# An attention and mixture-of-experts layer: shared halves added to the output by adding stores, gate weights in two pieces, down weights of every block by cast loads

**Profile.** How to read it: one execution, slowest core, us unless ns; L and a number is a source line. 1 busy time by engine, 2 the same in 40 slices (tenths; PEclk the granted TensorE clock), 3 DMA queues, 4 the chain that set the end, 5 groups by cost and what they waited for, 6 DMA issues and landing times.

```text
span 1738.9 us, 28943 instructions; the slowest of 8 cores (1703.8 to 1738.9 us)
## 1 busy us (share of the span) xinstructions
PE 1451.5 (83%) x8457; PEld 743.0 (43%) x8457; DVE 645.0 (37%) x1355; ACT 458.1 (26%) x892; POOL 630.3 (36%) x556
## 2 busy tenths in 40 slices
PE   6899999943889899796289938898999988899995
PEld 4566666521334344342044414344444444444442
DVE  3355554423889899321064301111121211112211
ACT  2365566520212122100010102222222222222221
POOL 4475556400022022100000204455565555455552
PEclk9999999967899999998589969999999999999998
DMA  9788887999174264999979984856465774655222
GB/s 195 145 114 139 138 139 127 135 183 247 48 147 78 70 147 78 175 194 152 149 156 135 129 155 158 245 108 181 110 176 112 188 222 92 158 124 83 31 32 37
DMA packets 70140, 236.21 MB, mean 136 GB/s; under 512 B 36974, under 2 KB 37230, under 8 KB 61552
## 3 DMA queue, kind: packets, MB, share of 16 engines
q0 software_dynamic: 53440, 174.47, 57.8%
q1 hardware_dynamic: 16560, 59.89, 10.7%
HBM read 594.13 MB, written 100.27 MB: 399 GB/s over the span
## 4 chain that ended last, share of the span: by engine, by line
PE 45%; DMA 30%; DVE 9%; issue 4%; another core or an unknown queue 4%; DVEq 3%; POOL 1%; ACT 1%; ACTq 0%; SPq 0%; POOLq 0%
PE pb L250 42%; DMA arena<-out 7%; DVE arena L1235 6%; DMA out<-arena 5%; DMA xn2d<-arena 4%; DMA arena<-gub,arena 4%; DMA arena<-wv 3%; DMA arena<-xn2d,arena 3%; DVEq L1234 3%; DMA arena<-sdn 2%; DMA arena<-edn,arena 2%; DVE arena L1460 1%; PE pb L561 1%; ACT arena L1004 1%
## 5 line engine op out<-in xcount | busy, mean ns | idle before, releaser
L250 PE MATMUL pb<-arena 128*128 128x512 bf16 (+6 forms) x7332 | 1400.4, 350 | 230.8 <-DVE arena L1476 70.7
L250 PEld LDWEIGHTS pb<-arena 128*128 128x128 bf16 (+3 forms) x7332 | 672.0, 101 | 895.9 <-issue 363.2
L1486 DVE TENSOR_TENSOR arena<-pb,arena 128x256 bf16<-128x256 f32 x234 | 91.2, 401 | 494.4 <-ACT arena L1004 472.9
L1235 DVE SCALAR_TENSOR_TENSOR arena<-arena 128x1024 bf16<-128x1024 f32 x144 | 202.0, 1403 | 33.8 <-DMA arena<-out 22.0
L1004 ACT ACTIVATE arena<-pb 128x256 bf16<-128x256 f32 x234 | 82.2, 366 | 349.8 <-PE pb L250 187.6
L780 POOL DMA_INDIRECT arena<-gub,arena x114 | 114.5, 1004 | 154.0 <-PE pb L250 116.4
L978 ACT ACTIVATE arena<-pb 128x512 bf16<-128x512 f32 x88 | 52.6, 597 | 444.6 <-PE pb L250 362.4
L789 POOL DMA_INDIRECT arena<-edn,arena x114 | 112.8, 990 | 85.8 <-PE pb L250 63.6
L874 ACT ACTIVATE arena<-pb,arena 128x256 bf16<-128x256 f32 x256 | 123.6, 567 | 62.3 <-PE pb L250 55.0
L747 POOL TENSOR_TENSOR arena<-arena 128x1024 f32<-128x1024 f32 x16 | 44.9, 2806 | 249.2 <-ACT arena L993 201.1
L704 POOL DMA_DIRECT2D gub<-egu x56 | 29.3, 525 | 247.2 <-PE pb L250 247.2
(11 more groups left out here) (146 smaller groups left out, 575.2 us busy)
## 6 DMA issues: line engine op xcount, KB each, us to landing
gub<-egu POOLq DMA_DIRECT2D x56, 704.0 KB, 16.8
out<-arena SPq DMA_DIRECT2D x48, 512.0 KB, 12.2
arena<-out SPq DMA_DIRECT2D x32, 512.0 KB, 14.2
dnb<-edn POOLq DMA_DIRECT2D x14, 704.0 KB, 20.1
arena<-x SPq DMA_DIRECT2D x16, 512.0 KB, 9.8
arena<-sgu POOLq DMA_DIRECT2D x3, 2048.0 KB, 25.8
arena<-gwb SPq DMA_DIRECT2D x1, 4608.0 KB, 20.0
xn2d<-arena SPq DMA_DIRECT2D x16, 256.0 KB, 22.2
```

The source lines that it names most:

```text
L250: return pe.matmul(o, a, b, start=first, stop=last, skip_group_check=True)
L1235: i = dve.scalar_tensor_tensor(bf(JUNK, C), f32(TP[t % 4], C), 1.0, f32(GWB + 4096 * e, C), ALU.mult, ALU.mult, accum_out=lg[:, t, e:e + 1])
L1486: dve.tensor_tensor(bf(HR[t % 2] + 512 * g, n), PB[bank][:, n:2 * n], bf(SGR[q % 2], n), ALU.mult).then_inc(sig, 1)
```

**Old kernel.**

| | before |
|---|---|
| time, median of 3 runs | 1778.55 us (1746.29 to 1812.51) |
| profiled execution, time | 1740.44 us |
| profiled execution, span of the slowest core | 1738.9 us |
| PE, DVE, ACT, POOL busy | 83%, 37%, 26%, 36% of the span |
| software queue q0 | 174.47 MB, 57.8% of 16 engines' span |
| hardware queue q1 | 59.89 MB, 10.7% |
| chain that ended last | PE 45%, DMA 30%, DVE 9% |

**Reference program.**

```python
# L0_attn_x: (8, 2048, 1024); one sequence per core
x = x + attention(layernorm(x))         # chunked softmax attention, scores scaled per position, Wout, bout
n = layernorm(x)                        # flattened to tokens
scores = softmax(n @ gate_w.T)          # 8 experts
_, topk_ids = top_k(scores, 2)
w = scores * in_topk
gu = einsum('nh,eih->nei', n, experts_gate_up)          # 2 * 1408 rows for each expert
h = silu(gu[..., :1408]) * gu[..., 1408:]
out = einsum('neh,ne->nh', einsum('nei,ehi->neh', h, experts_down), w)   # chosen experts alone matter
shared = (silu(n @ shared_gate_w.T) * (n @ shared_up_w.T)) @ shared_down_w.T   # 2816 wide
out = out + sigmoid(n @ shared_expert_gate_w.T) * shared
x = x + out
```

**Modification.** The output of each shared half is scaled by ScalarE into buffers of its own (`YS`) and added to `out` in DRAM by stores that add, issued by GpSimd. The loads of `out` in the second half, VectorE's addition there and GpSimd's addition in the first are gone. The router's gate weights come in a piece of three rows during attention and one of six after it, the shared gate's row first. The second half's up weights are split after 5 of 11 columns instead of 7. The first half of the down weights is no longer turned to bf16 in DRAM; both halves come by three indexed cast loads each, for every block. There are 56 slices to turn instead of 70, and they are issued in other places: 14 in attention, 36 in the first shared half and 6 in the second.

```diff
@@ -85,8 +85,9 @@
 HSH = XA[0]
 SG = [XN[0], XN[0] + 1024]
 JUNK = XN[0] + 2048
-GWB = B0 + REG - 36864
+GWB = B0 + 20480
 TP = [XR[0] + 4096 * i for i in range(6)]
+YS = [[TP[4], TP[5], B0 + 57344, B0 + 61440], TP[0:4]]
 
 SUMS = T8
 IDX = JUNK
@@ -128,8 +129,8 @@
 CF_N = 221
 
 PIECE = [(0, 8192), (8192, 8192), (16384, 6144)]
-DOWN1 = [(5632, 2048), (7680, 2048), (9728, 1536)]
-NCONV = 70
+DOWN = [(5632 * o + lo, n) for o in range(2) for lo, n in ((0, 2048), (2048, 2048), (4096, 1536))]
+NCONV = 56
 
 
 def build_nc():
@@ -151,7 +152,6 @@
     d_out = nc.dram_tensor("out", [T + 128, C], F32, kind="ExternalOutput")
     d_xn2 = nc.dram_tensor("xn2d", [T, C], BF16, kind="Internal")
     d_gub = nc.dram_tensor("gub", [(E - 1) * 128, 22528], BF16, kind="Internal")
-    d_dnb = nc.dram_tensor("dnb", [(E - 1) * 128, 5632], BF16, kind="Internal")
 
     AR = nc.alloc_sbuf_tensor("arena", [128, END], U8)
     PB = [nc.alloc_psum_tensor(f"pb{i}", [128, 512], F32) for i in range(8)]
...
@@ -454,7 +454,7 @@
                         if g == 0 and h == 0:
                             pe.wait_ge(sa_in[0 if c < 4 else 1 if c < 8 else 2], 16)
                         if g == 0 and h == 1:
-                            pe.wait_ge(sb_in[0 if c < 7 else 1], 16)
+                            pe.wait_ge(sb_in[0 if c < 5 else 1], 16)
                         for w in range(2):
                             bank = 2 * (c % 2) + w
                             sig = into(bank, "gu", h, g, c, w)
...
@@ -619,38 +619,24 @@
                     xn2_st[t % 2], 16)
                 if t + 10 < NT:
                     x_load(t + 10)
+                if t == 13:
+                    filled(sp, "v", 7, 3)
+                    filled(sp, "s", 6, 7, 1)
+                    sp.dma_start(f32(GWB, 3 * C), d_gw[:, 0:3 * C]).then_inc(gw_in[0], 16)
             filled(sp, "w", 7, 3)
+            filled(sp, "av", 7, 7)
             sp.wait_ge(bout_done, NT)
-            sp.dma_start(f32(GWB, 9 * C), d_gw[:]).then_inc(gw_in, 16)
+            sp.dma_start(f32(GWB + 12288, 6 * C), d_gw[:, 3 * C:9 * C]).then_inc(gw_in[1], 16)
             for i in range(10):
                 sp.wait_ge(x2_st[i], 16 * (2 if i < 6 else 1))
             for i in range(2):
                 filled(sp, "xn2T", 7, i)
                 sp.wait_ge(xn2_st[i], 16 * 8)
-
-            def tile_in(half, t):
+            for t in range(NT):
+                if t >= 4:
+                    sp.wait_ge(rt_done, t - 3)
                 sp.dma_start(f32(TP[t % 4], C), out3[t * 128:t * 128 + 128, :]).then_inc(
-                    t_in[half][t % 4], 16)
-
-            for half in range(2):
-                for t in range(4):
-                    if half == 1:
-                        sp.wait_ge(o_st[0][t], 16 * 4)
-                    tile_in(half, t)
-                for t in range(NT):
-                    if half == 0:
-                        sp.wait_ge(o1_done, t + 1)
-                    else:
-                        emptied(sp, "d", 1, t // 4, t % 4, 0)
-                        emptied(sp, "d", 1, t // 4, t % 4, 1)
-                    sp.dma_start(out3[t * 128:t * 128 + 128, :], f32(TP[t % 4], C)).then_inc(
-                        o_st[half][t % 4], 16)
-                    for u in ([] if t % 4 == 0 else [t - 1] if t % 4 < 3 else [t - 1, t]):
-                        if u + 4 < NT:
-                            sp.wait_ge(o_st[half][u % 4], 16 * (u // 4 + 1))
-                            tile_in(half, u + 4)
-            for i in range(4):
-                sp.wait_ge(o_st[1][i], 16 * 4)
+                    t_in[t % 4], 16)
 
         @block.gpsimd
         def _(pool):
@@ -697,15 +683,11 @@
                 for _ in range(count):
                     if turned[0] == NCONV:
                         return
-                    e, q = divmod(turned[0], 10)
+                    e, q = divmod(turned[0], 8)
                     turned[0] += 1
-                    r = (e + 1) * 128 + (16 * q if q < 8 else 64 * (q - 8))
-                    if q < 8:
-                        pool.dma_start(d_gub[r - 128:r - 112, :], d_egu[r:r + 16, :]).then_inc(
-                            cv[e + 1], 16)
-                    else:
-                        pool.dma_start(d_dnb[r - 128:r - 64, :], d_edn[r:r + 64, 0:5632]).then_inc(
-                            cv[e + 1], 16)
+                    r = (e + 1) * 128 + 16 * q
+                    pool.dma_start(d_gub[r - 128:r - 112, :], d_egu[r:r + 16, :]).then_inc(
+                        cv[e + 1], 16)
 
             norm1(0)
             pool.wait_ge(bo_in, 16)
@@ -719,7 +701,7 @@
                     for which in range(2):
                         for i in range(4):
                             square(n + 1, which, i)
-                            if n >= 0 and i < 2:
+                            if n >= 0 and i < 1:
                                 to_bf16(1)
                 if n == 6:
                     for i in range(6, 10):
@@ -737,17 +719,31 @@
             pool.wait_ge(ln2_done, NT)
             pool.dma_start(bf(A0 + S_DN + 20480, 1024), d_sdn[:, 10240:11264]).then_inc(
                 sa_in[4], 16)
-            pool.dma_start(bf(B0, 14336), d_sgu[:, 22528:36864]).then_inc(sb_in[0], 16)
-
-            for t in range(NT):
+            pool.dma_start(bf(B0, 10240), d_sgu[:, 22528:32768]).then_inc(sb_in[0], 16)
+
+            def shared_out(h, t):
+
                 for o in range(2):
-                    emptied(pool, "d", 0, t // 4, t % 4, o)
-                pool.wait_ge(rt_done, t + 1)
-                x = f32(TP[t % 4], C)
-                pool.tensor_tensor(x, x, f32(TP[4 + t % 2], C), ALU.add).then_inc(o1_done, 1)
-                if t % 4 < 3:
+                    emptied(pool, "d", h, t // 4, t % 4, o)
+                if h == 0:
+                    pool.wait_ge(t_in[t % 4], 16 * (t // 4 + 1))
+                else:
+                    pool.wait_ge(y_st[0][t % 4], 16 * 4)
+                pool.dma_start(out3[t * 128:t * 128 + 128, :], f32(YS[h][t % 4], C),
+                               accum_op=ALU.add).then_inc(y_st[h][t % 4], 16)
+
+            for i in range(10):
+                pool.wait_ge(x2_st[i], 16 * (2 if i < 6 else 1))
+            for g in range(4):
+                for c in range(2, 11):
+                    filled(pool, "gu", 0, g, c, 1)
                     to_bf16(1)
-            pool.dma_start(bf(B0 + 7 * S_UP, 8192), d_sgu[:, 36864:45056]).then_inc(sb_in[1], 16)
+                for j in range(4):
+                    shared_out(0, 4 * g + j)
+            pool.wait_ge(rt_done, NT)
+            pool.dma_start(bf(B0 + 5 * S_UP, 12288), d_sgu[:, 32768:45056]).then_inc(sb_in[1], 16)
+            for i in range(2, 4):
+                pool.wait_ge(y_st[0][i], 16 * 4)
             pool.dma_start(bf(B0 + S_DN, 11264), d_sdn[:, 11264:22528]).then_inc(sb_in[2], 16)
             filled(pool, "gu", 0, 3, 10, 1)
             for j in range(3):
@@ -757,10 +753,13 @@
             for o in range(2):
                 pool.dma_start(bf(A0 + S_DN + 11264 * o, 5632),
                                d_edn[0:128, 5632 * o:5632 * o + 5632]).then_inc(e0_in[3 + o], 16)
-            for g in range(1, 4):
-                for c in range(1, 11, 2):
-                    filled(pool, "gu", 1, g, c, 1)
-                    to_bf16(2)
+            for g in range(4):
+                if g > 0:
+                    for c in range(1, 10):
+                        filled(pool, "gu", 1, g, c, 1)
+                        to_bf16(1)
+                for j in range(4):
+                    shared_out(1, 4 * g + j)
             to_bf16(NCONV)
 
             def gather(t):
@@ -780,12 +779,8 @@
                     pool.indirect_dma_start(
                         bf(to + 2 * lo, n), None, d_gub[:], off, element_offset=lo,
                         bounds_check=last_row, oob_is_err=False).then_inc(pc[j], 16)
-                elif j == 3:
-                    pool.indirect_dma_start(
-                        bf(to + S_DN, 5632), None, d_dnb[:], off,
-                        bounds_check=last_row, oob_is_err=False).then_inc(pc[j], 16)
                 else:
-                    lo, n = DOWN1[j - 4]
+                    lo, n = DOWN[j - 3]
                     pool.indirect_dma_start(
                         bf(to + S_DN + 2 * lo, n), None, d_edn[:], off,
                         element_offset=128 * 11264 + lo,
@@ -796,7 +791,7 @@
                     emptied(pool, "rd", t, o)
                 if t == 0:
                     for i in range(4):
-                        pool.wait_ge(o_st[1][i], 16 * 4)
+                        pool.wait_ge(y_st[1][i], 16 * 4)
                 else:
                     pool.wait_ge(sc_done[(t - 1) % 2], 16 * ((t - 1) // 2 + 1))
                 pool.indirect_dma_start(
@@ -814,7 +809,7 @@
             for t in range(3):
                 gather(t)
             for e in range(1, E):
-                pool.wait_ge(cv[e], 16 * 10)
```

(78 more changed lines are left out.)

**Outcome.** Run time went up by 2.2%.

The changed kernel takes 1791.8 us (median of 10 runs) where the kernel before takes 1773.39 us beside it. The ratio is 1.022, with a 95% interval from 1.0147 to 1.0292. In a second measurement it was 1.0277 (1.0192 to 1.0362). The change makes the kernel slower; whether by more than 2% neither interval settles. Some executions are lengthened on one die whatever the kernel; the medians in us hold them, the ratios leave them out, and that is why the ratio is larger than the quotient of the medians (1.010).

A forecast was written before the change was run, and what follows sets the result against it. VectorE was taken to bound the first shared half, and TensorE's wait for VectorE's addition and `out` read-backs the second; 40 + 15 + 20 - 5 - 10 = 60 us saved of 1778.55, plus about 10 for clock: 1708 us, range 1650 to 1770.

The forecast's parts named there:

- the routed charge of 10 us: Routed part: reading the first half of the down weights as f32, twice the bytes, was charged 10 us.
- about 10 us for the clock: Whole kernel: about 10 us saved for the clock, which falls in stalls.
- 40 us from the second half: Second shared half: round trip through `out` and VectorE's additions removed, 40 us saved after keeping 30 us as a stall.
- 15 us from the seam to the routed part: Seam before the routed part: conversions no longer stand ahead of the first gathers, 15 us saved.
- 20 us from the end of attention: End of attention: conversions there fall from 28 to 14, shortening its wait and the store wait ahead, 20 us saved.
- less 5 us: First shared half: more conversions and adding stores, queued stores may hold ScalarE; nothing gained, 5 us charged.
- The wait of 29.7 us: End of attention: a wait in the kernel before, expected to shorten with 14 conversions instead of 28.
- the prediction kept 30 us: Seam between the halves: new stall of 30 us, `pick_two` and late up weights waiting behind queued adding stores.
- the crowded first half: First shared half: 36 conversions instead of 12, about 310 us of DMA against 228 us of matmul.
- the stall behind the adding stores at the seam: Seam between the halves: `pick_two` and late up weights wait behind queued adding stores, a new stall of 30 us.
- the wait for VectorE's addition: Second shared half: TensorE's 70.7 us wait for VectorE's addition, most of it expected to go.
- The way given for a slower end: Adding stores stuck behind conversions stall each first-half group by 20 us, the seam 50 more: 1815 us; slower 0.08.

**Why the kernel became slower, and where the prediction went wrong.**

**The main cause.** The prediction was 1708 us, faster than the kernel before; measured were 1791.8 us, at a ratio of 1.022. The change raised the indexed weight loads that GpSimd issues for each routed block but the first from seven to nine. On cores 0 to 3 this lengthened the waits between the engines, and the slowest core is one of these: the routed part grew from 683 to 781 us on core 2. With the same f32 bytes but five loads per block the kernel took 1737.6 us, against 1801.09 us with nine on the same chip, and the waits that no instruction of the core ended were gone from all cores (0 to 10 us, from 171 to 321 us on cores 0 to 3). With nine loads of which the first three brought their weights as bf16, half the bytes, the kernel was slow all the same, at 1.0368 (1.0255 to 1.048) of the kernel before. What follows the count without overlap is the time that TensorE waits for VectorE on cores 0 to 3, from 1060 to 1690 us: 42 to 64 us in the four profiles with nine loads, 19 to 40 us in the three with seven, 0 to 10 us with five. VectorE and GpSimd in each other's way is not enough of an explanation: ScalarE has the largest share of these waits on core 2 (200.0 us), and cores 4 to 7 issue the same loads and have 0 to 26 us in all.

The median routed stretch on each die, worked out as the span less the start of the first indexed load of up weights, in us:

| per block | cores 0 to 3 | cores 4 to 7 |
|---|---|---|
| 7 loads, first half bf16 (kernel before) | 684 | 670 |
| 7 loads, first half bf16 (rest of the change kept) | 702 | 674 |
| 9 loads, first half bf16 | 751 | 693 |
| 7 loads, all f32 | 714 to 727 (estimate, see below) | 704 |
| 9 loads, all f32 (the change) | 765 | 721 |
| 9 loads, all f32 (profiled again) | 761 | 714 |
| 5 loads, all f32 | 705 | 700 |

The estimate is the median span of cores 0 to 3 in nine runs, 1731 to 1744 us, less the start at 1017 us of the profiled run; that run was the longest of its ten, and its own four cores gave 710, 704, 755 and 753 us. Two loads more than seven cost about 35 to 50 us on cores 0 to 3 and 10 to 19 us on cores 4 to 7. The bytes cost about 20 to 30 us on cores 4 to 7, and 10 to 14 us at nine loads on cores 0 to 3. The time follows cores 0 to 3, and there the count is the larger part. From seven loads to five the stretch of cores 0 to 3 shrinks less, by some 10 to 20 us at the same bytes. The 18 us between the first two rows stay unexplained.

**The step that failed: the routed charge of 10 us.** The prediction charged 10 us for reading f32, from the 9.3 us that TensorE waited for such loads before, and said that GpSimd, busy 55.62 of 100 us, could hold two more issues per block. Measured, the routed part grew by 98 us on core 2, almost ten times the charge, and by 81 us in the median of cores 0 to 3. The charge was for the bytes alone, and the two further loads stood in the sum at nothing. GpSimd's share did stay moderate, at 437.86 of 780 us. What the share doesn't show is where the issues lie: three behind one output half, three behind the other, then up weights and the adding store, nearly without a gap. Beside such a run a copy on VectorE of core 2 started 5.7 us after the turns that it waited for; on core 7 it was 0.7 us. The warning stood in the kernel before as well: on core 2 ScalarE had 109.0 us of waits that no instruction of the core released. The prediction doesn't weigh it.

**The clock.** Of the 98 us, 46 are matmul time: TensorE was busy 656.6 us for 610.6 with the same instructions. Its granted clock in the stretch fell from 0.98 to 0.93 of 2.4 GHz, so in parts of it TensorE ran at 1.2 GHz, a granted clock of 0.50. On core 2 there are 26 such parts ahead of the last blocks (up to 1774 us), 22 of them right at a wait of TensorE for VectorE; before the change there were five, all at waits for weights. The other 52 us are idle time. The prediction credited about 10 us for the clock, for stalls that go, and charged nothing for it in this part. Both terms come back in part together: with five loads TensorE was 620.2 us busy at 0.95, and idle 81 us of 701.

**The bytes were also mis-sized.** On cores 4 to 7, where hardly any wait lacks a releaser, f32 instead of bf16 for half of the down weights cost about 20 to 30 us, not 10. On core 7 TensorE's wait for down weights went from 21.4 to 42.9 us. With five loads it was 44.5 us on core 2.

**The gains ahead of the routed part were half of what was forecast.** The sum had 40 us from the second half, 15 us from the seam to the routed part and 20 us from the end of attention, less 5 us: 70 us. The routed part starts 35 us earlier (median of the cores, 1011 for 1046 us), 42 us on core 2. Attention's end gave 4 to 9 us instead of 20: the first product of the shared half came at 396.9 us instead of 405.4 on core 2. The wait of 29.7 us that was to shrink there grew to 34.0 us on the same core 3: TensorE waits for VectorE, and VectorE first waits 35.2 us for a tile of `out`, so it was not the slices turned in attention alone that held it. The wait for stores ahead of it did shrink, its longest piece on core 2 from 18.8 to 7.5 us. From the first product of the first half to the last of the second the time fell by 15 us on core 2 (590 to 575), where 40 less 5 were forecast. The seam to the routed part, forecast at 15 us, gave 18 us there. The first half did not stay as long as it was. VectorE waited 91.1 us for tiles of `out` on core 2, where the core profiled before had 22.0 us, and at the seam the chain holds 47.13 us for the late up weights, where the prediction kept 30 us. Moreover the gain is mostly that of 14 slices not turned: with the bf16 copy back and fetched by one load, and all else of the change kept, the start went back to between 1036 and 1043 us, some 7 us ahead of the kernel before by the median. So the removal of the read-back and of VectorE's additions, which the prediction priced highest, bought little beyond that, by this comparison of one profile each.

**What was right.** The f32 bytes, the crowded first half and the stall behind the adding stores at the seam were all named. That the wait for VectorE's addition, 70.7 us in the kernel before, would go was right too. The way given for a slower end, stores stuck behind slices in the first half and at the seam, was not the one that came: all that lies ahead of the routed part was 35 us shorter, and with 8 of the 36 slices moved from the first half to attention the ratio stayed at 1.0191 (1.0083 to 1.0299). Not in the prediction was that one router product takes VectorE 1225 ns instead of 1403, with GpSimd's additions gone.

**What stays open.** Why these waits come on cores 0 to 3 and hardly on cores 4 to 7 isn't settled. The count of loads is shown as the cause; that the engines see each other's semaphores late is a reading of waits that no instruction explains, and the path on which a release would be held up isn't shown. Nor is the count parted from the length of the unbroken run: on core 2 the commonest longer run of GpSimd's issues is eight in the changed kernel, five in the kernel before and four with five loads, and no kernel was run that spreads nine loads out. One clue is in the pages: nine loads leave 45,662 packets under 512 B, five leave 27,358, which is (45,662 - 27,358) / 152 = 120 small packets for each indexed load on average. The Trainium skill, in "DMA: Bandwidth & Descriptors", section "Why a DMA increments its semaphore by 16 and not by 1", says that a DMA issued by GpSimd has all 16 engines write to its semaphore, whatever the transfer's shape. By that page the semaphore writes of a load don't depend on its shape, which would fit a price per load. No run here shows those writes, so it is an argument and not a finding.

**What to carry to other kernels.**

Count the indexed transfers that GpSimd issues per step, not only their bytes and not only GpSimd's busy share: here splitting one load into three, with the same bytes, took the kernel from 1.1% faster than before to 2.8% slower (each half of the down weights by one load, against three). Where the profile shows waits that no instruction of the core released, and only on some cores, find out what goes with them before adding more of it: here they were there at seven loads and gone at five. And when one change has several parts, ask of each mark in the trace which part moved it; here the earlier start came mostly from slices left out and not from the new stores.

**What the runs showed of the hardware.**

An indexed weight load costs GpSimd 0.99 us, plus 0.27 to 0.30 us up to the next one in an unbroken run. All 228 down loads of the changed kernel took 984 to 999 ns on core 2, and all 76 of the kernel with five loads, of 5632 elements for each partition instead of 1536 or 2048, 984 to 998 ns. In every kernel with seven or nine weight loads per block, engines of cores 0 to 3 had waits that no instruction of the core ended, up to 5.5 us long on core 2 of the changed kernel, and those of cores 4 to 7 had at most 26 us of them. Summed for each core from 1060 to 1690 us, they were 163 to 394 us on cores 0 to 3 over the kernels with nine loads, 111 to 325 us over those with seven and 0 to 10 us with five; nine and seven overlap here, five stands apart. An adding store of 512 KB took a median of 35.0 us from issue to landing in the crowded software queue, where the plain stores to `out` took 12.2 us in the kernel before, on the hardware queue.
